# Retention in a vision tower: scores copied to SBUF by ScalarE, score products over 64 channels, and steps moved between the engines

### What is the reference?

```python
def _layernorm(x, axis=-1, eps=1e-05):
    m = jnp.mean(x, axis=axis, keepdims=True)
    v = jnp.var(x, axis=axis, keepdims=True)
    return (x - m) / jnp.sqrt(v + eps)
...
        Q = _xpos(jnp.einsum('bsd,hde->bhse', X, W_Q), False)
        K = _xpos(jnp.einsum('bsd,hde->bhse', X, W_K), True)
        V = jnp.einsum('bsd,hde->bhse', X, W_V)
        scores = jnp.einsum('bhse,bhte->bhst', Q, K)
        p = jax.nn.softmax(scores, axis=-1) * Dmat[None]
        Y = jnp.einsum('bhst,bhte->bhse', p, V)
        Y = jnp.moveaxis(Y, 1, 2).reshape(b, s, H * DH)
        Yg = Y.reshape(-1, H, DH)
        mu = Yg.mean(axis=-1, keepdims=True)
        var = Yg.var(axis=-1, keepdims=True)
        Yn = ((Yg - mu) * jax.lax.rsqrt(var + 1e-05)).reshape(-1, H * DH)
        Yn = (Yn * gn_weight + gn_bias).reshape(b, s, H * DH)
        G = X @ W_G
        swish = G * jax.nn.sigmoid(G)
        return swish * Yn @ W_O
...
    h = h + _L1_attn_ref(_layernorm(h, axis=-1), L1_attn_W_Q, L1_attn_W_K, L1_attn_W_V, L1_attn_W_G, L1_attn_W_O, L1_attn_gn_weight, L1_attn_gn_bias)
```

### What was edited?

Retention is rewritten; the other stages stay.

- Scores: each image's two products (heads 0 to 3, heads 4 to 7) go over the 64 channels of their own heads, on partitions 0 to 63 and 64 to 127, where each went over all 128. ACT copies the scores to one of three SBUF tiles; DVE finds the maximum and shifts from there. The score PSUM is free after ACT's copy.
- The layer norm of the input is folded in: weights and values are centred by a product at the start, and PE turns h by a product with an identity scaled by each token's inverse deviation, made by DVE for 16 images at a time. The four normalising steps of DVE for each group are gone.
- The exponentials are turned as they are, and DVE multiplies by the decay on the way out of PSUM (it was POOL before the turn, with a copy by ACT behind it). The class token's keys of four images are turned and mixed together.
- The division by the softmax's sum is gone: the norm over a head takes eps times the squared sum instead. POOL adds the exponentials by halves, and DVE the last nine parts. The values' weights are centred over a head, so that its mean isn't subtracted any more. The inverse root is 11 small steps on DVE for four groups at once (it was POOL's power for each group). ACT copies y out of PSUM and squares it; POOL multiplies by the root and by the gate.
- The loop of ticks is written out in full, and the pipeline has 42 ticks (43 on DVE).

```diff
--- before.py
+++ after.py
...
+    PART, PARTS = 16, 3
+    NB = PART // G
+    YB, SW, SR = 6, 10, 3
+    HP = NH // 2
+    C = S + 1
+    WC = G * C
+    ROOT = 11
...
+        diag = [m.sb(f"t_diag{i}", [S, PART, C]) for i in range(PARTS)]
...
+        sc = [m.sb(f"t_sc{i}", [S, 2, HP, S]) for i in range(SR)]
+        lg = [m.sb(f"t_lg{i}", [S, 2, HP, S]) for i in range(2)]
+        ex = [m.sb(f"t_ex{i}", [S, G, HP, 2 * S]) for i in range(2)]
...
+        p_s, p_t = m.ps("t_ps", [S, 2, 512]), m.ps("t_pt", [128, 512])
+        p_y = [m.ps(f"t_py{i}", [S, G * NH, DH]) for i in range(2)]
...
+                def scaled_identity(p):
+                    wait(dve, s["x_turned"], (p - PARTS + 1) * NB)
+                    nc.vector.tensor_tensor(diag[p % PARTS][:], bc(ident_cls[:], 1, PART), bc(st["rstd"][:, p * PART:(p + 1) * PART], 2, C),
+                                            ALU.mult).then_inc(s["diag_made"], 1)
...
+                def shift(g, j):
+                    n = g * G + j
+                    q = n % 2
+                    dve.wait_ge(s["scores_kept"], n + 1)
+                    nc.vector.tensor_reduce(neg[q][:], sc[n % SR][:], X, ALU.max, negate=True).then_inc(s["maxed"], 1)
+                    dve.wait_ge(s["maxed"], n + 1)
+                    wait(dve, s["exped"], n - 1)
+                    nc.vector.tensor_tensor(lg[q][:], sc[n % SR][:], bc(neg[q][:], 3, S), ALU.add).then_inc(s["shifted"], 1)
...
+                def fade(g, j):
+                    n = g * G + j
+                    dve.wait_ge(s["p_turned"], n + 1)
+                    wait(dve, s["mixed"], n - 1)
+                    last = nc.vector.tensor_tensor(pt[n % 2][:], turned_p[:, 0:HP, :], decay[:], ALU.mult)
+                    if j == G - 1:
+                        last = nc.vector.tensor_tensor(pt_cls[:], bc(turned_p[:, HP, :], 1, G), decay_cls[:], ALU.mult)
+                    last.then_inc(s["pt_kept"], 1)
+                def keep_v_cls(g):
+                    wait(dve, s["mixed"], (g - 1) * G)
+                    nc.vector.tensor_tensor(v_cls[g % 2][:], cls_values, own[:], ALU.mult).then_inc(s["v_cls_ready"], 1)
...
+                def variance(g):
+                    wait(dve, s["root_steps"], ROOT * (g // NB - 1))
+                    dve.wait_ge(s["summed"], g + 1)
+                    nc.vector.tensor_reduce(tot[:], part[g % 2][:], X, ALU.add).then_inc(s["totalled"], 1)
+                    dve.wait_ge(s["squared"], g + 1)
+                    nc.vector.tensor_reduce(ss[:], sq[:], X, ALU.add).then_inc(s["squares_added"], 1)
+                    dve.wait_ge(s["totalled"], 3 * g + 1)
+                    nc.vector.tensor_tensor(tot_sq[:], tot[:], tot[:], ALU.mult).then_inc(s["totalled"], 1)
+                    dve.wait_ge(s["totalled"], 3 * g + 2)
+                    nc.vector.tensor_tensor(tot_sq[:], tot_sq[:], eps[:], ALU.mult).then_inc(s["totalled"], 1)
+                    dve.wait_ge(s["squares_added"], g + 1)
+                    dve.wait_ge(s["totalled"], 3 * g + 3)
+                    nc.vector.tensor_tensor(ve[g // NB % 2][:, g % NB, :], ss[:], tot_sq[:], ALU.add).then_inc(s["ve_ready"], 1)
+                def head_roots(q):
+                    dve.wait_ge(s["ve_ready"], (q + 1) * NB)
+                    wait(dve, s["yh_ready"], (q - 1) * NB)
+                    inverse_root(nc, dve, rs[q % 2][:].rearrange("p a b -> p (a b)"), ve[q % 2][:].rearrange("p a b -> p (a b)"), root[:],
+                                 s["root_steps"], q * ROOT)
...
+                for t in range(NG + LAST + 1):
+                    if t % NB == 0 and t // NB + 1 < B // PART:
+                        scaled_identity(t // NB + 1)
+                    run(shift, t - 2, 0)
+                    run(rotate_q, t - 1)
+                    run(fade, t - 3, 1)
+                    run(variance, t - 4)
+                    if t % NB == NB - 1 and 4 <= t < NG + 4:
+                        head_roots(t // NB - 1)
+                    run(shift, t - 2, 1)
+                    run(rotate_k, t - 1)
+                    run(fade, t - 3, 2)
+                    run(shift, t - 2, 2)
+                    run(statistics, early(t - 9))
+                    run(fade, t - 3, 3)
+                    run(shift, t - 2, 3)
+                    run(add, early(t - 8))
+                    run(add, late(t - 9))
+                    run(statistics, late(t - 10))
+                    run(fade, t - 2, 0)
+                    run(keep_v_cls, t - 2)
+                    run(gate, t - 1)
...
+                def head_norm(g):
+                    pool.wait_ge(s["root_steps"], (g // NB + 1) * ROOT)
+                    wait(pool, s["y_turned"], g - 1)
+                    nc.gpsimd.tensor_tensor(yh[g % 2][:], y[g % YB][:], bc(rs[g // NB % 2][:, g % NB, :], 2, DH), ALU.mult).then_inc(s["yh_ready"], 1)
+                def total(g):
+                    e = ex[g % 2][:].rearrange("p a i c -> p (a i) c")
+                    pool.wait_ge(s["exped"], (g + 1) * G)
+                    wait(pool, s["p_turned"], (g - 1) * G)
+                    ends = e[:, :, 0::2 * S - 1].rearrange("p (j i) a -> p j i a", i=HP)
+                    nc.gpsimd.tensor_copy(p_cls[g % 2][:, :, 0:NH].rearrange("p j (i a) -> p j i a", a=2), ends).then_inc(s["cls_gathered"], 1)
+                    keys = e[:, :, 1:2 * S - 1].rearrange("p i (a k) -> p i a k", a=2)
+                    nc.gpsimd.tensor_tensor(half[:].rearrange("p (i a) k -> p i a k", a=2), keys[:, :, :, 0:32], keys[:, :, :, 32:NP], ALU.add).then_inc(s["halved"], 1)
+                def total_rest(g):
+                    r = part[g % 2]
+                    wait(pool, s["totalled"], 3 * g - 3)
+                    pool.wait_ge(s["cls_gathered"], g + 1)
+                    nc.gpsimd.tensor_copy(r[:, :, 8].rearrange("p (j h) -> p j h", h=NH), p_cls[g % 2][:, :, 0:NH])
+                    pool.wait_ge(s["halved"], 2 * g + 1)
+                    nc.gpsimd.tensor_tensor(quarter[:], half[:, :, 0:16], half[:, :, 16:32], ALU.add).then_inc(s["halved"], 1)
+                    pool.wait_ge(s["halved"], 2 * g + 2)
+                    nc.gpsimd.tensor_tensor(r[:, :, 0:8], quarter[:, :, 0:8], quarter[:, :, 8:16], ALU.add).then_inc(s["summed"], 1)
...
+                def gated(g):
+                    pool.wait_ge(s["u1_ready"], g + 1)
+                    wait(pool, s["out_made"], g - 1)
+                    nc.gpsimd.tensor_tensor(u[g % 2][:], u1[g % 2][:], swish[:, g % SW, :], ALU.mult).then_inc(s["u_ready"], 1)
+                for t in range(NG + LAST):
+                    run(head_norm, t - 8)
+                    run(add_q, t - 1)
+                    run(total, t - 3)
+                    run(gated, t - 8)
+                    run(add_k, t - 1)
+                    run(total_rest, t - 3)
...
+                act.wait_ge(s["w_made"], 1)
+                nc.scalar.copy(wc[:, 0:G, :], images(pm1[:])).then_inc(s["w_kept"], 1)
...
+                def square(g):
+                    act.wait_ge(s["mixed"], g * G + G)
+                    wait(act, s["squares_added"], g)
+                    nc.scalar.activation(sq[:], p_y[g % 2][:], ACT.Square, scale=DH ** -0.5).then_inc(s["squared"], 1)
+                def keep_y(g):
+                    wait(act, s["yh_ready"], g - YB + 1)
+                    nc.scalar.copy(y[g % YB][:], p_y[g % 2][:]).then_inc(s["y_kept"], 1)
+                def keep_scores(g, j):
+                    n = g * G + j
+                    act.wait_ge(s["scored"], n + 1)
+                    wait(act, s["shifted"], n - SR + 1)
+                    nc.scalar.copy(sc[n % SR][:], scores).then_inc(s["scores_kept"], 1)
+                def exponent(g, j):
+                    n = g * G + j
+                    act.wait_ge(s["shifted"], n + 1)
+                    wait(act, s["summed"], g - 1)
+                    wait(act, s["p_turned"], (g - 1) * G)
+                    nc.scalar.activation(ex[g % 2][:, j].rearrange("p (a b) (c k) -> p a (b c) k", a=2, c=2), lg[n % 2][:], ACT.Exp).then_inc(s["exped"], 1)
...
+                for t in range(NG + LAST):
+                    run(keep_scores, t - 2, 0)
+                    run(square, t - 4)
+                    run(keep_y, t - 4)
+                    run(exponent, t - 2, 0)
+                    run(scale_y, t - 8)
+                    run(keep_scores, t - 2, 1)
+                    run(exponent, t - 2, 1)
+                    run(keep_scores, t - 2, 2)
+                    run(mask_k, t - 1, 0)
+                    run(exponent, t - 2, 2)
+                    run(keep_v, t - 1)
+                    run(gate_tanh, t - 1)
+                    run(mask_k, t - 1, 1)
+                    run(keep_scores, t - 2, 3)
+                    run(exponent, t - 2, 3)
+                    run(keep_x, t)
...
+                def score(g, j):
+                    n = g * G + j
+                    if j == 0:
+                        pe.wait_ge(s["q_ready"], g + 1)
```

(156 more changed lines are left out.)

287 lines of the change are left out of this document (89 added, 198 removed).

### Where does the old version spend its time?

How to read it: one execution, slowest core, us unless ns; L and a number is a source line. 1 busy time by engine, 2 the same in 40 slices (tenths; PEclk the granted TensorE clock), 3 DMA queues, 4 the chain that set the end, 5 groups by cost and what they waited for, 6 DMA issues and landing times. The chain is left out here.

```text
span 1796.1 us, 29904 instructions
## 1 busy us (share of the span) xinstructions
PE 1600.8 (89%) x9750; PEld 1219.2 (68%) x9750; DVE 1413.2 (79%) x2605; ACT 994.6 (55%) x2094; POOL 848.8 (47%) x764
## 2 busy tenths in 40 slices
PE   6999978885989968998998989999587999999999
PEld 5777757774984745665665656665486877777777
DVE  6888868884763777999999999997544788788786
ACT  6766635552224425555555555554132887788786
POOL 0000001113860016677777777776530776667675
PEclk9999989996559979998999989997585999999999
DMA  9988910001440000000000000000100544444542
GB/s 353 342 328 334 341 55 1 1 2 51 112 103 24 1 17 1 1 1 0 0 0 0 0 0 0 0 0 1 41 9 15 125 97 94 98 98 95 105 97 49
DMA packets 68772, 134.47 MB, mean 75 GB/s; under 512 B 26594, under 2 KB 39411, under 8 KB 62396
## 3 DMA queue, kind: packets, MB, share of 16 engines
q1 hardware_dynamic: 68668, 133.15, 25.1%
HBM read 124.31 MB, written 8.82 MB: 74 GB/s over the span
## 5 line engine op out<-in xcount | busy, mean ns | idle before, releaser
L1514 POOL TENSOR_TENSOR n_hsp<-n_hs,n_hsp 128x512 fp32r<-128x512 f32 (+1 forms) x204 | 277.2, 1362 | 174.6 <-ACT n_hsp L1577 168.7
L1533 DVE TENSOR_TENSOR n_hs<-n_ph,n_gate 128x512 f32<-128x512 f32 (+1 forms) x272 | 175.8, 660 | 84.3 <-ACT n_ph L1571 77.6
L1597 PE MATMUL n_ph<-n_xs,n_w 128*128 128x512 f32 (+1 forms) x816 | 231.8, 393 | 5.7 <-DMA n_b<-in_b2m 4.5
L1597 PE MATMUL n_py<-n_hsp,n_w 128*128 128x512 f32 (+1 forms) x816 | 226.8, 387 | 0.7 <-POOL n_hsp L1514 0.6
L1571 ACT ACTIVATE n_ph<-n_ph,n_b 128x512 f32<-128x512 f32 (+1 forms) x272 | 174.6, 642 | 53.0 <-PE n_ph L1597 52.4
L1046 POOL TENSOR_TENSOR t_pd<-t_ex,decay 65x512 f32<-65x512 f32 x128 | 191.1, 1493 | 24.0 <-ACT t_ex L1103 24.0
L412 POOL TENSOR_TENSOR a_pr<-a_ex,a_inv 65x260 f32<-65x260 f32 x32 | 19.7, 616 | 386.3 <-DVE a_inv L395 386.3
L1057 POOL TENSOR_TENSOR t_rs<-t_ve,minus_half 65x16 f32<-65x16 f32 x64 | 187.6, 2932 | 21.0 <-DVE t_ve L996 20.6
L145 DVE TENSOR_TENSOR tok_xl<-tok_x,tok_xh 128x2560 fp32r<-128x2560 f32 (+2 forms) x80 | 171.6, 2178 | 23.6 <-ACT tok_xh L139 23.6
L1597 PEld LDWEIGHTS n_ph<-n_xs,n_w 128*128 128x128 f32 x816 | 149.4, 191 | 46.9 <-DVE n_hs L1533 13.4
L1577 ACT CAST n_hsp<-n_hs 128x512 fp32r<-128x512 f32 (+1 forms) x272 | 162.0, 596 | 24.4 <-DVE n_hs L1533 22.6
(11 more groups left out here) (219 smaller groups left out, 3526.8 us busy)
## 6 DMA issues: line engine op xcount, KB each, us to landing
tok_x<-in_patches SPq DMA_DIRECT2D x48, 1280.0 KB, 6.2
n_gate<-gates_by_expert SPq DMA_DIRECT2D x60, 512.0 KB, 4.8
tok_x<-in_patches SPq DMA_DIRECT2D x16, 768.0 KB, 5.2
weighted_rows<-r_woh SPq DMA_DIRECT2D x16, 260.0 KB, 3.5
selt<-weighted_rows SPq DMA_DIRECT2D x16, 260.0 KB, 3.2
out<-n_ho SPq DMA_DIRECT2D x32, 130.0 KB
n_gate<-gates_by_expert SPq DMA_DIRECT2D x8, 320.0 KB, 5.0
r_idxb<-chosen_rows SPq DMA_DIRECT2D x16, 130.0 KB
```

The source lines that it names most:

```text
L1514: nc.gpsimd.tensor_tensor(hsp[n % HB][1][:, c], hs[n % HS][:, c], hsp[n % HB][0][:, c], ALU.subtract).then_inc(low_by_pool, 1)
L1533: nc.vector.tensor_tensor(hs[n % HS][:, c], p_h[n % 4][:, c], gate[e // 2][:, e % 2, c], ALU.mult).then_inc(scaled, 1)
L1597: ins = nc.tensor.matmul(out, w[i], x[j], start=first and i + j == 0, stop=last and i == 1)
```

### How long did it take before?

| what | value |
|---|---|
| time, median of 3 (lowest to highest) | 1802.93 us (1796.79 to 1813.34) |
| the profiled execution: time / span | 1797.92 / 1796.1 us |
| busy over the span: PE, PEld, DVE, ACT, POOL | 89%, 68%, 79%, 55%, 47% |
| mean granted TensorE clock of the profiled execution | 0.901 |
| retention: first load of its weights issued | at 646.90 us |
| retention: first and last output product (L1215) | 729.8 and 1291.8 us |

### What was expected?

Retention was taken as bound by DVE, PE close behind. A tick falling from 18.1 to 14.8 us saves 32 x 3.3 = 106 us; some 15 us given back leave 1803 - 91 = 1712 us, between 1672 and 1765.

### Faster or slower?

The kernel now needs 12.0% more time.

The kernel after takes 2020.24 us (median, 2016.25 to 2022.59) against 1800.66 us before on the same chip: a ratio of 1.120, 95% interval 1.114 to 1.126, 220 us slower. The prediction was 1712 us.

A forecast was written before the change was run, and what follows sets the result against it.

The forecast's parts named there:

- The step that failed: Retention, steady part: with four engines so even, waits remain, and a tick falls from 18.1 to 14.8 us.
- DVE was to need 12.8 us a tick: Retention: DVE's work falls from about 16.8 to about 12.8 us a tick after its lost and gained steps.
- PE was to need 13.5 us: Retention: PE's work falls from 16.4 to about 13.5 us a tick.
- ACT and POOL, put at 10 or 11 us: Retention: ACT and POOL, with copies and halvings, come to 10 or 11 us a tick.
- the nine-part sum, small steps, roots and scaled identity: DVE in retention: these added steps cost an estimated 2 us a tick.
- The saving on the scores: PE in retention: if products on the two halves of the rows overlap, some 1.8 of 4.6 us a tick go.
- The way to end slower that it named: PE in retention: clock held at 0.54, about 21 us a tick, about 1900 us; slower by over 1% had 0.04.
- Three more ticks, the centring of the weights and the tail: Retention's pipeline, start and end: three more ticks, centring and a longer tail give back some 15 us.
- DVE's terms: DVE per tick: loses 5.0 and 3.3 us, gains 2.1 us of fades and 2 us of small work.
- the five passes and the reciprocal: DVE in retention: y, its mean, centring, head norm, gate and the reciprocal go, an estimated 3.3 us a tick.
- PE's savings: PE in retention: some 1.8 us a tick from overlapping score products and perhaps 0.8 from grouping the class tokens.
- the turning of h: PE in retention: it becomes a product and counts against PE's savings; no size given.

### Why was the prediction wrong?

It forecast 1712 us, between 1672 and 1765, 91 us faster; the kernel takes 2020 us, 220 us slower.

- **The main cause.** The scores now reach DVE by a copy on ACT, and in ACT's fixed list the fourth copy of a tick stands behind the copy of the values, which waits for PE's last mixing of the same tick. So the copy comes 5.6 us after the scores (1004.0 to 1009.6 us in the trace), 2.5 us of it the wait and 3.1 us ACT's own steps. Behind it stand DVE's shift and addition to h, and behind those PE's turning of the next group, which waits up to 5.9 us. A third buffer for the values, which takes only that wait away, brought the kernel from 2020 to 1870 us, 151 of the 220 us. The copies put alone into the old kernel, in which DVE had read the scores from PSUM directly, cost 120 us (1919 against 1800 us), though ACT's wait before the values stayed at 1 us there. From the fourth scores to the end of their copy it was 3 us, and PE's wait for h rose from 1.0 to 3.9 us a tick.
- **The step that failed** was the one from work to tick: "With four engines so even, waits between them remain, and I expect a tick of 14.8 us". The work itself was sized well. From 730 to 1200 us a tick is 26.5 us (18.8 before). DVE was to need 12.8 us a tick; it is busy for 285 of 470 us, 16.1 us of a tick, of which the lengthening by POOL is by an estimate from the rows 3.3 us (2.0 on one small product, 0.5 on the other, four shifts 0.2 longer each), so 12.8 us. PE was to need 13.5 us at the clock of the kernel before, 0.93; it is busy for 18.1 us at 0.72. Busy time times clock, a rough measure of its work, is 18.1 x 0.72 = 13.0 us after, where 13.5 x 0.93 = 12.6 was forecast and 17.1 x 0.93 = 15.9 was needed before. ACT and POOL, put at 10 or 11 us, are busy for 11.6 and 8.0. The work fell; the mean tick rose from 18.2 to 25.5 us, where 14.8 was forecast, since it is set by a loop through all engines' lists and no longer by the fullest engine. The prediction never walked that loop. It counted ACT's copies as work on an engine with slack, and did not ask behind what they stand and who waits for them.
- **A second cause that it left out**: the place of DVE's variance steps and roots, ahead of the second shift and of the rotation of k for which PE waits. Two of the small products read SBUF alone, and POOL's sums run beside them: a product of 32 columns took 2.18 us beside a POOL pass of 2.39 us and 0.18 us elsewhere. In every fourth tick the eleven root steps add 3.3 us, and such ticks took 30.7 us, the others 25.8. With the variance steps and the roots moved to a place where DVE idles the kernel took 1935 us, 85 us less, about half of it in the ticks with roots; how much of the rest is POOL's hold is open. With the third buffer as well it took 1838 us, and with ACT's fourth copy of scores moved ahead of the values too, 1786 us, 13 us below the kernel before. That the nine-part sum, small steps, roots and scaled identity "cost an estimated 2 us" was right for a free DVE (2.1 us by their rows).
- **The saving on the scores** was expected at 1.8 us a tick if the two halves overlap. They do, in part: the four records of one image take 0.66 us at the full clock where they took 1.04, and the next product starts after 0.59 instead of 0.88 us, so about 1.2 us a tick. It lies on an engine that now waits.
- **The way to end slower that it named**, the clock, did occur as an effect: 0.72 in the steady part against 0.93. Its mechanism was half right: a PE that waits more is granted less. But it was to carry the loss, and for the most part it doesn't: with PE's waits filled by idle products the clock was 0.84 and the time still 1989 us, 31 us less. The rest of the way to 0.93 was not reached; but the third buffer took back 151 us with the clock at only 0.79.
- **Three more ticks, the centring of the weights and the tail**, booked at 15 us, cost nothing: the first turning of h comes 3.5 us earlier than before, and from the last turning of h to the last output product it is 69.5 us (68.9 before).
- **Slips in its sums**, none of which changes the outcome. DVE's terms give 12.6 us, not 12.8, and the five passes and the reciprocal, put at 3.3 us, were 3.6. PE's savings take 16.4 to 13.8 us, and the turning of h adds to that (1.08 us where it was 0.43, at the full clock), so 13.5 was too low. PE's 13.5 us at a clock of 0.93 would be 23 us at 0.54, not 21, and the time by its own working some 1965 us, not 1900.
- **What stays open.** With the three edits (the third buffer, the variance steps and roots later, the fourth copy ahead) the tick is 18.1 us, not the 14.8 forecast, though PE and DVE are busy for 399 and 361 of 470 us. Its trace still has DVE waiting 77 us in 350 for copied scores, the shift at 1,060 ns and the clock at 0.83, and its ticks with roots last 20.9 us, the others 17.8; which of these is worth most was not tried. Nor was DVE's reading the scores from PSUM in the rewritten kernel, ACT's fourth copy moved ahead without the third buffer, or the product over 64 channels alone.

### What carries over to other kernels?

Work that moves to an engine with slack moves into that engine's list: read what stands before it there and what that waits for, then walk once around the tick from the step that is last to the step that is first, before dividing work by engines. In the rewritten kernel ACT's wait before one copy was 4.6 us a tick with a step of the loop behind it, and a third buffer for the step that waits gave 4.8 us a tick back. Even where that wait stayed at 1.0 us, in the old kernel with the copies put in, the tick grew by 4.1 us. Steps that come only in every fourth tick need a place with slack as well: look at the longest ticks and not at the mean alone. ACT, busy for 55% of the time, was free for work, not for latency.

### What did the runs show of the hardware?

- A product on DVE whose operands all lie in SBUF is held by a POOL pass that runs beside it: 32 columns took 174 ns at the least and 2,174 ns in the median, ending with POOL's pass. The shift takes 0.70 us with its scores in SBUF when free, as with its scores in PSUM (695 ns), and took 2.19 us beside POOL's halving of 2.39 us in the best of the rewritten kernels; its mean went to 912 ns in the rewritten kernel and 1,060 ns in the best. POOL's next product, 0.73 us when free, took 1.20 us there. The maximum over one operand, started 0.03 us after the same halving, was not held: 0.69 us. The Trainium skill, on the page SBUF — State Buffer, section "SBUF: two separate sides", says that VectorE with two SBUF inputs and GpSimd reading SBUF lock each other out for a whole instruction; the traces agree, and here the small product names the same tensor twice.
- Two score products on partitions 0 to 63 and 64 to 127 take 0.66 us together where they took 1.04 over all 128, both at the full clock. The Trainium skill, on the page TensorE: Matmul & The Clock Gate, section "Part 3: Packing small matmuls — row/col tiling", says that products in distinct row groups run at the same time; the trace agrees in direction, by 0.88 to 0.59 us from start to next start.
- The granted clock moves between its two levels within a tick. After a wait of 5.9 us PE's turning of h took 1.94 us at a granted clock of 0.50 (1.2 GHz, 1012.4 to 1014.3 us); in the kernel with the third buffer for the values, after a wait of 1.3 us, it took 1.08 us at 1.00 (2.4 GHz, 1014.66 to 1015.70 us).
